# Seven quarter products instead of eight in four gated 1024x1024 layers

**Profiler page.** One profiled execution on the slowest core, in us unless ns is written; L12 is line 12 of the kernel. 1 busy time (PEld: TensorE's weight loads), 2 busy tenths in 40 slices (PEclk: granted clock), 3 DMA queues, 4 the chain that ended last, 5 costly groups with the idle time before them and its releaser, 6 DMA issues.

```text
span 2702.0 us, 34905 instructions
## 1 busy us (share of the span) xinstructions
PE 2666.4 (99%) x12304; PEld 1206.8 (45%) x12304; DVE 1531.2 (57%) x2932; ACT 1771.6 (66%) x3650; POOL 936.8 (35%) x751
## 2 busy tenths in 40 slices
PE   6899999999999999999999999999999999999998
PEld 3344444444444444444444444444444444444444
DVE  6655555655555556555555565555555555555542
ACT  5866666666666666666666666666666666666663
POOL 2433333333333333333333333333333333333332
PEclk9999999999999999999999999999999999999999
DMA  4433333333333333333333333333333333333311
GB/s 156 133 111 106 103 115 118 118 103 102 103 105 103 121 115 120 111 113 103 102 102 106 120 113 111 110 111 110 103 102 102 102 102 102 102 102 103 103 63 51
DMA packets 159439, 289.11 MB, mean 107 GB/s; under 512 B 21024, under 2 KB 24096, under 8 KB 159264
## 3 DMA queue, kind: packets, MB, share of 16 engines
q1 hardware_dynamic: 159264, 286.89, 32.4%
HBM read 152.59 MB, written 134.23 MB: 106 GB/s over the span
## 4 chain that ended last, share of the span: by engine, by line
PE 96%; issue 1%; ACT 1%; DVE 1%; POOL 0%; DMA 0%; SPq 0%; POOLq 0%
PE banks L205 96%; ACT normed L273 0%; POOL w_hi L468 0%; DMA xs<-x_t 0%; ACT n_hi L282 0%; ACT banks L258 0%; DVE stats L328 0%; DVE w_lo L379 0%; DVE n_lo L352 0%; POOL coef_turned L456 0%; ACT banks L264 0%; DVE gated L319 0%; POOLq L48 0%; DVE gated L313 0%; SPq L166 0%
## 5 line engine op out<-in xcount | busy, mean ns | idle before, releaser
L205 PE MATMUL banks<-n_hi,w_hi 128*128 128x512 f16 x4096 | 1556.1, 380 | 18.0 <-DVE n_lo L352 16.0
L205 PE MATMUL banks<-n_lo,w_hi 128*128 128x512 f16 x4096 | 1555.9, 380 | 0.0
L205 PE MATMUL banks<-n_hi,w_lo 128*128 128x512 f16 x4096 | 1555.6, 380 | 0.0
L462 POOL TENSOR_TENSOR xs<-xs,gated 128x512 f32<-128x512 f32 x512 | 836.2, 1633 | 1703.9 <-DVE gated L319 1703.9
L258 ACT ACTIVATE banks<-banks,bias,z_scale 128x512 f32<-128x512 f32 x512 | 384.1, 750 | 886.1 <-PE banks L205 886.1
L273 ACT ACTIVATE normed<-xs,coef 128x128 f32<-128x128 f32 x2048 | 857.0, 496 | 24.4 <-DVE coef L346 24.4
L313 DVE TENSOR_TENSOR gated<-normed,banks 128x512 f32<-128x512 f32 x512 | 351.7, 687 | 800.5 <-ACT banks L258 800.5
L205 PEld LDWEIGHTS banks<-n_hi,w_hi 128*128 128x128 f16 x4096 | 401.3, 98 | 506.3 <-DVE n_lo L352 19.1
L205 PEld LDWEIGHTS banks<-n_hi,w_lo 128*128 128x128 f16 x4096 | 401.6, 98 | 485.6 <-issue 4.1
L205 PEld LDWEIGHTS banks<-n_lo,w_hi 128*128 128x128 f16 x4096 | 401.4, 98 | 483.5 <-issue 2.8
L319 DVE SCALAR_TENSOR_TENSOR gated<-banks,threshold,gated 128x512 f32<-128x512 f32 x512 | 380.2, 743 | 327.0 <-ACT banks L264 327.0
(11 more groups left out here) (31 smaller groups left out, 107.3 us busy)
## 6 DMA issues: line engine op xcount, KB each, us to landing
out_t<-xs SPq DMA_DIRECT2D x512, 256.0 KB, 2.0
xs<-out_t SPq DMA_DIRECT2D x384, 256.0 KB, 2.8
xs<-x_t SPq DMA_DIRECT2D x128, 256.0 KB, 3.0
landing<-w_t SPq DMA_DIRECT2D x24, 512.0 KB, 3.8
w_hi<-w_t SPq DMA_DIRECT2D x4, 512.0 KB, 6.9
w_lo<-w_t SPq DMA_DIRECT2D x4, 512.0 KB, 7.9
w_all<-w_sums SPq DMA_DIRECT2D x24, 64.0 KB, 5.6
w_sums<-w_sum SPq DMA_DIRECT2D x24, 0.5 KB, 8.3
```

The costliest lines, as they stand in the source:

```text
L205: last = nc.tensor.matmul(banks[:, e, :], w[:, half, e, k * P:(k + 1) * P], n[:, j, :], start=(k == 0 and w is w_hi and n is n_hi), stop=( ...
L462: nc.gpsimd.tensor_tensor(xs[:, i % X_RING, :], xs[:, i % X_RING, :], gated[:, i % 2, :], ALU.add).then_inc(summed, 1)
```

**Starting point.**

| what | before |
|---|---|
| time, median of 3 runs (range) | 2704.85 us (2703.47 to 2705.35) |
| the profiled execution, its time / its span | 2703.79 us / 2702.0 us |
| granted TensorE clock, mean share | 0.996 |
| TensorE busy / ScalarE / VectorE / GpSimd | 99% / 66% / 57% / 35% |
| chain that ended last, share of TensorE | 96% |
| `gating` 128x512, one | 687 ns |
| `keep` 128x512, one | 743 ns |
| `low_part` 128x512, one | 684 ns |
| `high_part` 128x512, one | 617 ns |
| statistics 128x256, one | 419 ns |
| sigmoid 128x512, one | 750 ns |
| residual sum on GpSimd 128x512, one | 1633 ns |
| DMA, mean over the span | 107 GB/s |

**Reference program.**

```python
def layer(coeffs, W, b, threshold):
    gate = sigmoid(einsum('bcnd,ed->bcne', coeffs, W) + b)
    gated = coeffs * gate
    return where(abs(gated) < threshold, 0.0, gated)

x = x + layer(_gn(x), L0_W, L0_b, L0_threshold)
...
x = x + layer(_gn(x), L3_W, L3_b, L3_threshold)
```

**Modification.** A step is now two blocks. The product [C11 C12; C21 C22] = [A11 A12; A21 A22][B11 B12; B21 B22] (A: halves of the output and input channels of W; B: halves of the input channels by the two blocks) is made by Strassen's scheme in Winograd's form: seven products of quarters, with combinations S of A (made once per layer, split, stored to DRAM as `w_split`, reloaded) and T of B (four subtractions, on GpSimd). A product is a phase of 4 tiles with 4 chunks and the same three fp16 matmuls each. VectorE sums the products to C11, C22, C12 and C21 in PSUM, with `u_sum` and `v_sum` in SBUF. Elementwise instructions work on pairs of tiles, 128x1024. A step has 14 slots of half a phase; each engine's queue is filled slot by slot. Three of a tile's four normalising instructions stay on ScalarE, the fourth is on GpSimd; eight of the fourteen low parts are on GpSimd. The residual sum is a DMA from GpSimd's queue that adds x from DRAM to `gated`, from where it is stored; `x` is read from DRAM a second time for it. X_SCALE is 128 instead of 256.

```diff
...
+PHASES = 7
+A11_B11, A12_B21, S2_T2, S1_T1, S3_T3, S4_B22, A22_T4 = range(PHASES)
+QUARTER = 4
+SLOTS = 2 * PHASES
+STEP_TILES = PHASES * QUARTER
+POSTS = 8
+C11, C22, C12, C21 = 0, 2, 4, 6
+POST_SLOT = {3: C11, 4: C11 + 1, 9: C22, 10: C22 + 1, 11: C12, 12: C12 + 1, 13: C21, 14: C21 + 1}
+POST_PHASE = {C11: A12_B21, C22: S3_T3, C12: S4_B22, C21: A22_T4}
+B11, B21, B12, B22 = range(4)
...
+LOAD_SLOT = [-9, -8, -2, -1, 0, 0, 3, 4]
+STAT_SLOT = [-7, -6, 0, 1, 2, 2, 5, 6]
+NORM_SLOT = [(1, 1), (2, 2), (3, 4), (5, 5), (6, 6), (7, 7), (10, 11), (12, 13)]
+BATCHES = 4
+SPREAD_SLOT = [0, 2, 5, 9]
+LOW_ON_POOL = {(A11_B11, 0), (A11_B11, 1), (A12_B21, 1), (S2_T2, 1), (S1_T1, 0), (S3_T3, 1), (A22_T4, 0),
+               (A22_T4, 1)}
...
+        def bank(step, phase, pair):
+            first = (PHASES * step + phase) % 2 * QUARTER + 2 * pair
+            return slice(first, first + 2)
...
+        def split_of(slot):
+            step, r = divmod(slot + 3, SLOTS)
+            if step < 0 or step >= steps or (step == 0 and r // 2 in (A11_B11, A12_B21)):
+                return None
+            return step, r // 2, r % 2
...
+        def prep_of(step):
+            layer, t = divmod(step, layer_steps)
+            e = t - PREP_STEP
+            if layer + 1 < LAYERS and 0 <= e < QUARTER:
+                return layer + 1, e
+            return None
...
+        PART_PHASES = [(A11_B11, A12_B21), (S3_T3,), (S1_T1, A22_T4), (S2_T2, S4_B22)]
...
+            def tile(step, phase, e):
+                layer = step // layer_steps
+                quarter = (PHASES * step + phase) % N_RING
+                for k in range(QUARTER):
+                    if e == 0 and k % 2 == 0:
+                        wait_low(pe, step, phase, k // 2)
+                    if step == 0 and k == 0:
+                        pe.wait_ge(w_lo_ready, first_split(phase, e))
+                    if e == 0 and k == 0 and step % layer_steps == 0 and layer > 0:
+                        pe.wait_ge(w_reloaded[0][phase], 16 * layer)
+                        pe.wait_ge(w_reloaded[1][phase], 16 * layer)
+                    for w, n in ((w_hi, n_hi), (w_hi, n_lo), (w_lo, n_hi)):
+                        last = nc.tensor.matmul(
+                            banks[:, bank(step, phase, e // 2).start + e % 2, :],
+                            w[:, phase, e, k * P:(k + 1) * P], n[:, quarter, k, :],
+                            start=(k == 0 and w is w_hi and n is n_hi), stop=(k == QUARTER - 1 and w is w_lo))
+                last.then_inc(products, 1)
...
+                for phase in range(PHASES):
+                    for e in range(QUARTER):
+                        a, half = divmod(e, 2)
+                        if half == 0:
+                            if phase == A11_B11 and step > 0:
+                                pe.wait_ge(kept, POSTS * (step - 1) + C12 + a + 1)
+                            if phase == A12_B21 and step > 0:
+                                pe.wait_ge(kept, POSTS * (step - 1) + C21 + a + 1)
+                            if phase == S2_T2:
+                                pe.wait_ge(first_saved, 2 * step + a + 1)
+                            if phase == S1_T1:
+                                pe.wait_ge(kept, POSTS * step + C11 + a + 1)
+                            if phase == S3_T3:
+                                pe.wait_ge(u2_ready, 2 * step + a + 1)
+                            if phase == S4_B22:
+                                pe.wait_ge(u4_ready, 2 * step + a + 1)
+                            if phase == A22_T4:
+                                pe.wait_ge(kept, POSTS * step + C22 + a + 1)
...
+            def copy_first(step, a):
+                act.wait_ge(products, products_of(step, A11_B11, 2 * a + 1))
+                if step > 0:
+                    act.wait_ge(c21_ready, 2 * (step - 1) + a + 1)
+                nc.scalar.activation(u_sum[:, 2 * a:2 * a + 2, :], banks[:, bank(step, A11_B11, a), :],
+                                     ACT.Copy).then_inc(first_saved, 1)
...
+            for slot in range(-SLOTS, SLOTS * steps + 1):
+                step, r = divmod(slot, SLOTS)
+                if 0 <= step < steps:
+                    if r in (1, 2):
+                        copy_first(step, r - 1)
+                prep = prep_of(step)
+                post = post_of(slot)
+                if post:
+                    gate(*post)
+                split = split_of(slot)
+                if split:
+                    high_part(*split)
+                for norm in norms_of(slot):
+                    normalise(*norm)
+                if post:
+                    magnitude(*post)
+                if prep and r == 0:
+                    sum_piece(*prep, 0)
+                    sum_piece(*prep, 1)
+                if prep and 3 <= r <= 6:
+                    high_weights(*prep, r - 3)
...
+            def add_saved(step, phase, a, saved, to, ready):
+                dve.wait_ge(products, products_of(step, phase, 2 * a + 1))
+                rows = slice(2 * a, 2 * a + 2)
+                product = banks[:, bank(step, phase, a), :]
+                nc.vector.tensor_tensor(product if to is None else to[:, rows, :], saved[:, rows, :], product,
+                                        ALU.add).then_inc(ready, 1)
...
+            def gating(step, post):
+                n, a = POSTS * step + post, post_pair(post)
+                dve.wait_ge(gates, n + 1)
+                if n >= GATED_RING:
+                    dve.wait_ge(stored[n % GATED_RING], 16 * (n // GATED_RING))
+                else:
+                    dve.wait_ge(w_lo_ready, 4 * QUARTER)
                 nc.vector.scalar_tensor_tensor(
-                    out=gated[:, i % 2, :], in0=banks[:, e, :], scalar=threshold[:, layer:layer + 1],
-                    in1=gated[:, i % 2, :], op0=ALU.is_ge, op1=ALU.mult).then_inc(kept, 1)
-            def statistics(j):
-                dve.wait_ge(x_loaded[j % X_RING], 16 * (j // X_RING + 1))
-                for h in range(2):
-                    half = xs[:, j % X_RING, h * 2 * N_IN_SAMPLE:(h + 1) * 2 * N_IN_SAMPLE]
-                    col = j % tiles * SAMPLES + 2 * h
-                    last = nc.vector.bn_stats(
-                        stats[:, :, col:col + 2].rearrange("p v s -> p s v"), half)
+                    out=gated[:, n % GATED_RING, :, :], in0=z_of(step, post), scalar=1.0 / X_SCALE,
+                    in1=normed(post_quarter(post), step, a), op0=ALU.mult, op1=ALU.mult).then_inc(gated_ready, 1)
+            def keep(step, post):
+                n, layer = POSTS * step + post, step // layer_steps
+                dve.wait_ge(magnitudes, n + 1)
+                nc.vector.scalar_tensor_tensor(
+                    out=gated[:, n % GATED_RING, :, :], in0=z_of(step, post), scalar=threshold[:, layer:layer + 1],
+                    in1=gated[:, n % GATED_RING, :, :], op0=ALU.is_ge, op1=ALU.mult).then_inc(kept, 1)
...
+            for slot in range(-SLOTS, SLOTS * steps + 1):
+                step, r = divmod(slot, SLOTS)
+                prep = prep_of(step)
+                post = post_of(slot)
+                b = spread_of(slot)
+                if b is not None and b >= BATCHES:
+                    spread_coef(b)
+                if 0 <= step < steps:
+                    if r in (3, 4):
+                        sum_c11(step, r - 3)
+                    if r in (5, 6):
+                        sum_u2(step, r - 5)
+                    if r in (7, 8):
+                        sum_u4(step, r - 7)
+                    if r in (9, 10):
+                        sum_u3(step, r - 9)
+                        sum_c22(step, r - 9)
+                    if r in (11, 12):
+                        sum_c12(step, r - 11)
+                    if r == 13:
+                        sum_c21(step, 0)
+                if r == 0 and step > 0:
+                    sum_c21(step - 1, 1)
+                if post:
+                    gating(*post)
+                split = split_of(slot)
+                if split and split[1:] not in LOW_ON_POOL:
+                    low_part(*split)
+                if prep and r == 2:
+                    scale_weights(*prep)
+                for s, j in stats_of(slot):
+                    if s > 0:
+                        statistics(s, j)
+                        if j % 2 == 1:
+                            aggregate(BATCHES * s + j // 2)
+                if post:
+                    keep(*post)
+                if prep and 3 <= r <= 6:
+                    low_weights(*prep, r - 3)
...
-            def add(i):
-                pool.wait_ge(kept, i + 1)
-                nc.gpsimd.tensor_tensor(xs[:, i % X_RING, :], xs[:, i % X_RING, :], gated[:, i % 2, :],
-                                        ALU.add).then_inc(summed, 1)
...
+            def add(step, post):
+                n = POSTS * step + post
+                r = n % GATED_RING
+                src, blk = x_of(step)
```

(172 more changed lines are left out.)

710 lines of the change are left out of this document (442 added, 268 removed).

**Outcome.** Run time went up by 15.9%.

The kernel with the change takes 3133.49 us, median of 4 runs (3132.68 to 3134.27), against 2704.74 us of the kernel before in the same runs (4 runs, 2703.47 to 2705.35): 1.1585 times the time, 95% interval 1.1569 to 1.1602. It became 429 us slower. The forecast was slower with 0.56 and 2770 us, range 2600 to 2890 us; the direction held, the size did not.

A forecast was written before the change was run, and what follows sets the result against it. TensorE bound the kernel before; afterwards VectorE, ScalarE and GpSimd queues were to bind. 32 steps of 79 to 84 us, plus weights 70 to 100 and start and end 75, gave 2675 to 2865; 2770 us taken, range 2600 to 2890.

The forecast's parts named there:

- The removed work: TensorE: seven eighths of the matmuls stay, 336 per step of two blocks, 72.9 us a step, 2333 us in 32 steps.
- The ring: VectorE and ScalarE alternate on a finished pair through in-order queues: about 7 us per finishing slot, 57 us for eight.
- The widths: Instructions twice as wide: sum, gate, product, magnitude, comparison estimated at 1.2, 1.4, 1.2, 1.0 and 1.2 us.
- GpSimd's chain behind the fourth slot: GpSimd's queue: DMA issue, three T subtractions and a low part, about 13 us, delay TensorE's fifth product.
- The adding DMA: GpSimd's DMA that adds the residual: its issue was counted in the queue work after the fourth slot, about 13 us together.
- the light slots: Six slots finishing no pair: at least 20 us of VectorE's queue, within 79 us a step including hops.
- At worst: After the fourth slot VectorE is ready at 12 us but gets its pair at 17, making 84 us a step.
- the steps with weights: Twelve steps that also split weights: 6 to 8 us more each, 70 to 100 us in all.
- start and end: Time at the kernel's start and end, put at 75 us together.

**Why the forecast had the direction and not the size.**

**The main cause.** The seven products save matmuls, but TensorE needs a pair of tiles done every 5.2 us, fourteen times a step, and the other three engines cannot keep that pace. A slot is the time of one pair, half a phase, numbered 0 to 13. In eight slots (0, 3, 4 and 9 to 13) a pair of outputs is finished, and there VectorE and ScalarE work in turn on that pair, each in its queue's order: sum, gate, product, magnitude, comparison, and the next sum stands behind the comparison. That ring takes 6.96 us in a plain finishing slot and 58.7 in the eight. In the six light slots (1, 2 and 5 to 8) GpSimd's subtractions T of the inputs and its low parts (the small halves of the split operands) come on top. A step takes 89.7 us where its 336 matmuls need 72.5, which more than eats the eighth of the matmuls that was saved. With only the comparison moved one slot back, same work everywhere, five of the finishing slots came to 5.2 or 5.3 us, the step to 82.0 and the kernel to 2938 us instead of 3133. With only the T subtractions cut to 8 columns the step took 83.9 and the kernel 2940. With both, plain steps took 74.7 us on average and the kernel 2753. So the order of the ring is worth 7.7 us a step alone, GpSimd's subtractions 5.8 alone, and the two together 15.0 of the 17.2.

Even then the kernel is 48 us slower than the one before, because twelve steps that also split the next layer's weights cost 18 us more than a plain one.

**The sum of the 3133 us**, from the starts of the steps: 32 times 72.5 is 2320; 17.2 us more in each of 32 steps is 550; 12.3 more in each of 12 steps that also split the next layer's weights is 148; 85 pass at the start (ScalarE's first copy of a finished pair comes at 90.2, of which 5.2 is TensorE's work on that pair); the remaining 30 are in the first step, at changes of layer and at the end.

**What held.** The removed work: 336 matmuls a step at TensorE's pace. The ring: about 7 us were forecast per finishing slot and 57 for eight; the trace has 6.96 in the plain ones and 58.7 for eight, 1.7 more, of which 1.4 is slot 3. The widths: sum, gate, product, magnitude and comparison were put at 1.2, 1.4, 1.2, 1.0 and 1.2 us and took 1.22, 1.42, 1.22, 1.01 and 1.28. GpSimd's chain behind the fourth slot did hold up TensorE's fifth product, as the forecast said. The adding DMA was counted only as an issue in GpSimd's queue; leaving it out with the residual sum gained nothing (3194 us), and outside slots 5 to 8 no slot of a plain step changed by more than 0.1 us.

**What failed, first: the light slots, above all slots 5 to 8.** The forecast put VectorE's queue in the six light slots at 20 us, 22 with the hops between engines. At worst it added 5: VectorE would be ready 12 us after the fourth slot, and GpSimd's chain (an adding DMA's issue, three T subtractions and a low part, 13 us) would let TensorE hand over its fifth product only at 17. That made 79 to 84 us a step. The light slots take 31.0 us: 9.5 in slots 1 and 2, and 21.5 in slots 5 to 8, where 17 was the worst case. Three terms were too small.

- GpSimd's chain from the issue to the low part took 15.2 us. Its four two-input operations took 10.1, about as forecast; but its normalisations, and the small instructions that make their coefficients, were not in the sum: with the issue they took 5.1 us, where the forecast had 1.2 for the issue.
- TensorE, having waited 5.4 us, ran its next six to nine matmuls at half the pace, up to 2 us more.
- VectorE's own queue there is not 12 us long. With the T subtractions cut to 8 columns it was full for 16.4 us, and the four slots took 17.1. So with the subtractions out of the way these slots still take 17 us, not 12.

The forecast also let only GpSimd pay when the two engines meet, as in the kernel before. Here VectorE pays too: the same low part takes 1.25 us alone and 3.02 beside GpSimd. In slots 5 to 8 that is not what ends last, for VectorE waits 2.6 us for TensorE behind it; it counts in slots 4 and 13 once the ring is shortened (4.31 and 3.98 us). ScalarE waited 5.2 us for a T operand in slot 2, and the gate behind it made slot 3 last 8.4 us; without the subtractions it lasted 7.0.

With the finishing slots' 1.7 us a step is 5.7 us longer than the forecast's worst case, 180 us in 32 steps. That is half of the miss of 363 us.

**Second: the steps with weights.** They were put at 6 to 8 us more, 70 to 100 in all. They cost 12.3 each, 148 in all, some 60 us more than forecast, and 18 each once the plain step was at TensorE's pace. What keeps them long was argued and not tested: the forecast added up instructions, and it did not count that ScalarE's high part, VectorE's low part and GpSimd's combinations of one piece wait for each other in turn, and that GpSimd's T subtractions come later for it. No run took the weights away.

**Third: the choice within the sum.** The sum ended between 2675 and 2865 us, and 2770 was its middle, though "at worst" was the case that the chain of GpSimd's queue described; that choice is some 80 us of the miss. The last 40 are the start and the rest: the start alone is 85 us, 115 with the 30 above, where start and end together were given 75. What holds the start up was not tested.

**A step of the experiments that failed.** Making the magnitude first was to save 5 us a step and cost 35 us in all. It shortened the ring in slots without a low part (from 6.96 to 6.23 us) and lengthened it where VectorE's low part stands ahead of the comparison (from 7.1 to 8.5). In a queue kept in order, an instruction moved back takes those that wait for it along.

**What to carry to other kernels.**

When work moves from the engine that binds to engines with free time, busy shares say little: at 67%, 57% and 66% none was full, and still the kernel lost 16%. Write the chain of one unit through all in-order queues, from the first result to the instruction that the next unit stands behind, and compare its length with the pace that the bound engine needs. If the chain is longer, put the last step of a unit behind the first step of the next one; here that alone was 6%.

**What the hardware showed beyond what was expected.**

- VectorE and GpSimd hold each other up when both read two SBUF operands. VectorE's 128x1024 low part took 1.21 to 1.25 us alone and 2.7, 3.0, 4.0 and 4.3 us beside GpSimd's two-input operations; GpSimd's subtractions took 2.34 to 2.36 alone and up to 3.3. VectorE's sum with one operand in PSUM kept its 1.20 us beside a GpSimd subtraction (at 731.29 in the trace after). The Trainium skill, page "GPSIMD Engine Reference", section "Specifications", names contention with VectorE instructions that have two SBUF inputs; the traces agree.
- In these rows the one that came later paid. The four stretched low parts of VectorE above each ended 1.1 us after GpSimd's instruction, nearly their whole length alone (at 735.43 behind 734.35 in the trace after). In all four GpSimd was already at work when the low part started, in the two longest at a normalisation of 0.9 us just ahead of the subtraction. Where VectorE had started 0.2 us ahead (728.75) it took 1.30 us and GpSimd 3.33. In the kernel before VectorE's low part came 0.2 us ahead of nearly every residual sum of GpSimd and took 0.68 us, and GpSimd's sum took 1.64 instead of 1.26, so there only GpSimd paid.
- After a wait of 5.4 us TensorE's matmuls came at 0.43 us instead of 0.216, the lower of its two levels (1.2 instead of 2.4 GHz), for nine matmuls (six in the step after); the granted clock of a plain step was 0.94, and 1.00 in the run in which TensorE did not wait. The Trainium skill, page "TensorE: Matmul & The Clock Gate", section "Part 1: The HAM clock gate", says that "the default state is throttled, and activity releases the throttle"; these rows agree.
- Less work can cost time: without the adding DMA the kernel was 60 us slower, in plain steps all of it in slots 5 to 8, where GpSimd's instructions now met VectorE's at another point (a low part of 2.71 us instead of 1.25, another of 3.10 instead of 2.12).
